# VectorE's order within a step of a fused graph attention and mixture-of-experts kernel

**Profiler page.** The page is one execution under the profiler, slowest core; times in us unless marked ns, Lnnn a source line. Parts: engine busy times, 40 slices in busy tenths (PEclk is TensorE's granted clock), DMA queues, the critical chain, the costliest instruction groups (busy, mean ns, idle before and its releaser), DMA issues.

```text
span 388.1 us, 8185 instructions
## 1 busy us (share of the span) xinstructions
PE 335.8 (87%) x2940; PEld 232.6 (60%) x2940; DVE 316.9 (82%) x772; ACT 181.6 (47%) x373; POOL 163.2 (42%) x141
## 2 busy tenths in 40 slices
PE   1686793798699998998998999998999999999997
PEld 0452362386268477477477478477478478488473
DVE  4889979889987987987987987987987987985564
ACT  2677483655154453453453454363364365263120
POOL 7299649155534234234234234244244244143120
PEclk9989699689899999999999999999999999999999
DMA  8989200140100200200200200200200200000000
GB/s 235 328 178 301 96 0 0 27 154 11 59 15 2 69 14 0 69 13 0 69 13 0 69 13 0 69 13 0 69 13 0 64 13 0 0 15 3 0 15 14
DMA packets 10367, 19.63 MB, mean 51 GB/s; under 512 B 1969, under 2 KB 7329, under 8 KB 10350
## 3 DMA queue, kind: packets, MB, share of 16 engines
q1 hardware_dynamic: 10344, 19.40, 17.3%
q10 hardware_dynamic: 6, 0.01, 0.0%
HBM read 18.01 MB, written 1.39 MB: 50 GB/s over the span
## 4 chain that ended last, share of the span: by engine, by line
DVE 44%; issue 23%; PE 21%; ACT 6%; DMA 3%; POOL 1%; SPq 1%; DVEq 1%; ACTq 0%
DVE work L888 6%; PE psum L1284 4%; PE psum L1281 4%; PE psum L1280 4%; DVE gact L974 3%; DVE madj L847 3%; DVE acc_o L1002 3%; PE psum L1244 3%; DVE cmp_gt L952 2%; DVE picked L954 2%; ACT work L607 2%; ACT work L612 2%; DMA stage<-ex_out 2%; DVE stat L865 2%; DMA work<-gat_a 1%
## 5 line engine op out<-in xcount | busy, mean ns | idle before, releaser
L509 POOL TENSOR_TENSOR work<-work 128x992 f16<-128x992 f32 (+3 forms) x33 | 64.7, 1962 | 44.2 <-ACT work L612 44.2
L1280 PE MATMUL psum<-ew,h_hi 128*128 128x512 f16 x176 | 67.6, 384 | 1.3 <-ACT h_hi L640 1.2
L1281 PE MATMUL psum<-ew,h_hi 128*128 128x512 f16 x176 | 67.7, 384 | 0.0
L1244 PE MATMUL psum<-flat_hi,in_hi 128*128 128x124 f16 (+1 forms) x352 | 59.2, 219 | 1.1 <-POOL flat_lo L513 1.1
L1244 PE MATMUL psum<-flat_lo,in_hi 128*128 128x124 f16 (+1 forms) x352 | 59.2, 219 | 0.0
L1244 PE MATMUL psum<-flat_hi,in_lo 128*128 128x124 f16 (+1 forms) x352 | 59.2, 219 | 0.0
L518 POOL TENSOR_TENSOR h_lo<-hid,h_hi 128x496 f16<-128x496 f32 (+1 forms) x22 | 36.2, 1645 | 53.4 <-ACT h_hi L640 53.4
L1203 PE MATMUL psum<-v_hi,work 128*128 128x257 f16 x242 | 54.8, 273 | 0.0
L1204 PE MATMUL psum<-v_lo,work 128*128 128x256 f16 x242 | 54.8, 273 | 0.0
L855 DVE CUSTOM_DVE_ANT_0 ttr_out<-madj,t_row 128x1354 bf16<-128x1354 bf16 x22 | 45.3, 2061 | 0.9
L1284 PE MATMUL psum<-ew,h_lo 128*128 128x512 f16 x176 | 45.2, 379 | 0.0
(11 more groups left out here) (184 smaller groups left out, 696.6 us busy)
## 6 DMA issues: line engine op xcount, KB each, us to landing
adj_sb<-adj SPq DMA_DIRECT2D x11, 592.4 KB
stage<-ex_out SPq DMA_DIRECT2D x8, 512.0 KB, 5.9
out<-acc_o SPq DMA_DIRECT2D x11, 112.0 KB
xall<-x SPq DMA_DIRECT2D x1, 1120.0 KB
xall<-x SPq DMA_DIRECT2D x2, 512.0 KB, 4.5
stage<-sh_in SPq DMA_DIRECT2D x2, 512.0 KB, 10.4
stage<-ex_in SPq DMA_DIRECT2D x2, 512.0 KB, 12.1
adj_sb<-adj SPq DMA_DIRECT2D x10, 63.5 KB
```

The source lines that it names most:

```text
L509: nc.gpsimd.tensor_tensor(scored(p_lo[:, u], t, u), scored(prob[:, u % 2], t, u), scored(p_hi[:, u], t, u), ALU.subtract).then_inc(plo_don ...
L1244: ins = mm(bank[:, c * P:c * P + rows(t)], lhsT=a[:, w, k, cols], rhs=b[:, k, 0:rows(t)], start=(n == 0), stop=(n == len(terms) - 1))
L1280: mm(bank, lhsT=h_hi[:, 1, k, :], rhs=ew[:, 0, k, cols], start=(k == 0), stop=False)
L1281: mm(bank, lhsT=h_hi[:, 1, k, :], rhs=ew[:, 1, k, cols], start=False, stop=False)
```

**Timings so far.**

- time of the profiled execution: 389.92 us
- its span: 388.1 us
- TensorE busy: 335.8 us, 87%
- VectorE busy: 316.9 us, 82%
- ScalarE busy: 181.6 us, 47%
- GpSimd busy: 163.2 us, 42%
- chain that ended last: VectorE 44%, "issue" 23%, TensorE 21%, ScalarE 6%
- loop step from 196.78 to 225.81 us: 29.03 us: TensorE 26.84, VectorE 24.26, ScalarE 13.59, GpSimd 10.68 busy, granted clock 1.00
- third unit's scores in that step: start at 208.28 us, 0.99 us for both softmaxes

**Computes.**

```python
# graph attention, on layer-normed x
h = inp @ W;  Wh1 = h @ a[:256];  Wh2 = h @ a[256:]
e = leaky_relu(Wh1 + Wh2.T, 0.2);  mask = adj > 0
att = softmax(where(mask, e, -1e12), axis=1)
neg = -softmax(where(mask, -e, -1e12), axis=1)
x = x + elu(concatenate([att @ inp, neg @ inp], axis=1) @ wtrans)
# feed-forward, on layer-normed x
shared = swiglu(flat @ shared_in_w.T) @ shared_out_w.T + shared_out_b
g_idx = argmax(flat @ group_gate_w.T + group_bias)         # 2 groups of 4 experts
topv, topi = top_k(softmax(logits of that group), 2);  topv /= topv.sum() + 1e-8
h_expert = swiglu(flat @ expert_in_w.T)
routed = cnt @ expert_out_bias + sum_e comb[:, e] * (h_expert @ expert_out_weight[e].T)
x = x + shared + routed
```

**Modification.** Four things move in VectorE's program, and no instruction is added or taken away. The second half of the gate chain (from the comparison with 2.0 to the weights of the two experts) becomes `gate_end` and runs behind the third unit's scores. The next tile's mask and its first maximum run before the expert gate product (`swiglu(f, 1)`). The second maximum and the shifts stay behind that product. In the last part `gate_end` follows `gate` at once, as before.

```diff
-            def prepare(t, last=False):
-                prepare_mask(t, last)
-                prepare_max(0)
-                prepare_max(1)
-                prepare_shift(t)
-
...
                 gates_c.link(nc.vector.tensor_reduce(picked[:, :], cmp_gt[:, :, :], AX_X, ALU.add))
+
+            def gate_end(t):
+
                 gates_c.link(nc.vector.tensor_scalar(picked[:, :], picked[:, :], 2.0, None, ALU.is_lt))
                 after(dve, cnt_tr, t)
...
                 gate(f)
                 swiglu(f, 0)
                 scores(t, 2)
+                gate_end(f)
                 if first:
                     weight_lo(11)
                     weight_lo(13)
+                if more:
+                    prepare_mask(t + 1, last_next)
+                    prepare_max(0)
                 swiglu(f, 1)
                 if more:
-                    prepare(t + 1, last_next)
+                    prepare_max(1)
+                    prepare_shift(t + 1)
                 add_shared(f)
                 tail_start(t)
...
                 gate_start(f, last_logit_ps)
                 gate(f)
+                gate_end(f)
                 for n, p in enumerate(END_ORDER[1]):
```

**Forecast.** TensorE (26.84 of 29.03 us a step) and VectorE were taken to hand the limit to each other; eight loop steps at 1.15 us give 9.2, 389.55 - 9.2 = 380.3, stated as 380.8 us, range 377.5 to 386.0.

**Effect.** Faster: a run takes 1.5% less time than it did.

The changed kernel takes 383.72 us (median of four runs, 382.81 to 384.33), against 389.62 us for the kernel before: a ratio of 0.985, 95% interval 0.983 to 0.987, or 5.9 us less. So it is faster by 1.5%, clear of the noise.

A forecast was written before the change was run, and what follows sets the result against it.

The forecast's parts named there:

- a net 1.15 us for each of eight loop steps: Loop steps: TensorE waits of 0.48 and 0.96 us go, counts' transpose costs 0.3; net 1.15 us a step, 9.2 in all.
- third scores, tanh and shift column come sooner: VectorE and ScalarE in a loop step: third scores and tanh start 1.02 us sooner, shift column 1.5 to 2.2 us sooner.
- TensorE's waits of 0.48 us for the copied counts and 0.96 us for the shift column go: TensorE in each loop step: both waits, 0.48 us for copied counts and 0.96 us for the shift column, disappear.
- the counts' transpose was expected 0.3 us later: TensorE in a loop step: its counts now stand behind the third scores, so it starts about 0.3 us later.
- The expert gate product 0.25 us later: VectorE in a loop step: product starts 0.25 us later, behind the moved mask and first maximum.
- strongest way to the slower side: Mask, maximum and GpSimd's third subtraction slow each other; expert product over 1.5 us late; near 391.5 us; chance of slower 0.06.
- Step 1 counted as nothing: First step, filled with weight work: claimed to gain nothing from the change.
- Step 10, also counted as nothing: Last step, which prepares nothing for a next tile: claimed to gain nothing.

**Why the direction was right and the size too large.**

The forecast was 380.8 us with a range of 377.5 to 386.0; measured were 383.7, a gain of 5.9 us where 8.8 had been forecast. The direction and the range held; the mechanism held in part, and the sum did not.

**The main cause of the outcome.** In the loop TensorE has under 27 us of work a step and waits for VectorE in the rest. The change takes 2.30 us of idle time out of VectorE's queue, the gap before the expert gate product, and puts most of it back as time in which VectorE's instructions stand still behind GpSimd's. Four terms are the same in both kinds of loop step, long and short: the gap goes (-2.30); the mask takes 2.29 us in place of 0.86, behind GpSimd's third subtraction (+1.43); the second maximum 1.56 in place of 2.36 (-0.80); the first shift instruction 0.84 in place of 0.16, behind the low part of the expert product (+0.68). The two kinds differ in the rest:

- Where VectorE's addition of the comparisons gets in ahead of GpSimd's second subtraction, the comparison with 2.0 takes 1.07 us in place of 1.67 (-0.60), and a wait of 0.30 for the shared tanh comes. Together -1.29 us; the step went from 28.62 to 27.29 us, -1.33.
- Where the addition stands still for the whole subtraction (2.15 us in place of 0.23), the comparison had taken 0.17 us and now takes 1.06, behind the low part of the shared product (+0.89). Together -0.10 us; the step went from 29.03 to 28.94 us, -0.09.

Four of the eight loop steps were of the second kind before, and three after. Experiments bear the cause out. With the third subtraction cut to almost nothing, and one small instruction left out so that the addition always starts first, the mask took 0.89 us again and the kernel 368.8 us, against 378.0 with the subtraction whole and that instruction left out too. With the end of the gate chain moved alone the kernel took 376.9 us, faster than with both parts moved: that part fills the gap by itself (2.30 to 0.36 us), and the mask and first maximum, moved as well, only come behind GpSimd's third subtraction. With the addition out of the race in both, moving them as well took the kernel from 370.7 to 378.0 us. With the mask and first maximum moved alone it took 379.7 us: the addition stood still in its steps 3 to 8, but all of them last 27.5 us, where the changed kernel has three of 28.94.

**The failed step: a net 1.15 us for each of eight loop steps, 9.2 us in all.** The eight steps gave 7.3 us, from 230.13 to 222.83. The forecast read its terms from one step of 29.03 us and took all from the second on to be like it; only four were. In just that kind the change gave 0.09 us and not 1.15. That a total near the forecast came out is in part luck: it is the mean of steps that gave 1.3 us, steps that gave 0.1, two that gave 1.7 because the addition lost in the old run and not in the new, and one that lost 0.3 the other way round. The term that was missing is the time that VectorE stands still behind GpSimd. The addition's 2.15 us for 64 numbers per partition stood in the old trace, and the forecast did not ask what it meant.

**That VectorE's third scores, tanh and shift column come sooner.** Counted from the step's start, the third scores came 1.01 us sooner in the kind of step that the forecast had read (12.59 in place of 13.60), against 1.02 forecast: right. The shift column, said to come 1.5 to 2.2 us sooner, came 0.09 us sooner there (23.95 in place of 24.04). In the short kind it came 1.33 sooner (22.30 in place of 23.63).

**That TensorE's waits of 0.48 us for the copied counts and 0.96 us for the shift column go** was right in both kinds. But where the counts' transpose was expected 0.3 us later, it came 0.98 us later in the long kind and TensorE waited 1.52 us for it, where 0.53 had been. With the 0.51 for the expert product the waits there add up to 2.03 us in place of 1.97. In the short kind the transpose made TensorE wait for nothing.

**The expert gate product 0.25 us later** was far too little: 2.53 us in the long kind (19.41 us into the step in place of 16.88), 1.29 in the short (17.76 in place of 16.47). The forecast had named this as its strongest way to the slower side: the mask and GpSimd's third subtraction slow each other, the product comes over 1.5 us late, the first expert pair waits, 391.5 us. The mask did stand still, 1.43 us in nearly every step, while that subtraction kept its 1.60 us; the product was that late in the three long steps. But TensorE waited only 0.49 to 0.51 us for the product's high part, and the price was wrong.

**What the order of two starts cost.** In steps 3, 4 and 6 of the changed kernel the addition started 0.01 to 0.04 us behind GpSimd's subtraction, and the step took 28.94 us, 1.66 more than the 27.28 of the others. In the old order this made a step only 0.42 us longer (29.04 against 28.62), because the comparison behind it would have stood still anyway, still ahead of the shared gate product. Leaving out one small instruction ahead of the addition, so that it always starts first, brought the changed kernel from 383.7 to 378.0 us and the old one only from 389.6 to 387.7. Between these two the change is worth 9.7 us.

**Step 1 counted as nothing.** Its end came 1.2 us later than before (109.30 against 108.09 us), but 0.6 us of that were there at its beginning (72.17 against 71.56), where both kernels do the same. Step 10, also counted as nothing, gave 0.3 us (24.52 to 24.25), so that the span fell by 6.4 us in all. Over the other kernels step 1 took from 34.4 to 36.4 us. What the change does to step 1 was not tried by itself and stays open.

**What to carry to other kernels.**

When an instruction of one engine has two lengths in a trace, lay it beside the timelines of the other engines, here GpSimd's: what stands still counts as busy, and shows in no wait. Read more than one step of a loop before taking the terms of a sum from it. Work that is moved into a gap has to fit it after the other moves too, and has to be looked at for what runs beside it there; here either of two moves alone was better than both. What a lost race costs depends on what stands behind it: 0.4 us a step while the next instruction would have been held up anyway, and 1.7 once that instruction had moved away.

**What the runs showed of the hardware.**

- A VectorE instruction on 8 numbers per partition (the comparison with 2.0) took 0.17 us or up to 1.95 us, by what GpSimd was doing; the addition on 64 took 0.23 or 2.15 us. Instructions that read PSUM (the gate products, 0.67 us) and the reduction (0.22 us) were the same with GpSimd busy or idle.
- It goes the other way as well. In the loop steps of the kernel before, and with the end of the gate chain moved alone, GpSimd's low part of the expert product started level with VectorE's first maximum and took 2.56 us, where the low part of the shared product, of the same shape, takes 1.13. From the latter kernel, first the shared, then the expert product's:

```profile
231.12 1.13 POOL L518 TENSOR_TENSOR h_lo<-hid,h_hi 128x496 f16<-128x496 f32 x1 [2.48 <-ACT h_hi L640]
...
235.78 2.56 POOL L518 TENSOR_TENSOR h_lo<-hid,h_hi 128x496 f16<-128x496 f32 x1 [1.01 <-ACT h_hi L640]
```

- Which of two instructions won when they started within 0.01 us of each other changed from step to step of one loop with the same data flow, and gave one program steps of 27.29 and 28.94 us. Where VectorE's addition started 0.02 to 0.10 us behind GpSimd's subtraction it lost every time, and where it started 0.15 us or more ahead it got through every time.
